# Three more waits a sample on TensorE, ahead of the projection of v

## The diff under test

The projection of v gets a wait of its own for the tile that it reads, by block: t0_copied for block 0, t_copied of block 0 for block 1, crT_loaded for block 2. That is one more wait instruction in each of 192 calls, three a sample. A sample had 765 instructions on TensorE and has 768.

```diff
             def project_v(slot, n, l):
+                if l == 0:
+                    pe.wait_ge(t0_copied, n + 1)
+                elif l == 1:
+                    pe.wait_ge(t_copied[0], n + 1)
+                else:
+                    pe.wait_ge(crT_loaded[n % 2], 16 * (n // 2 + 1))
                 y2_free(slot)
                 src = (cT, xT[(slot - 1) % 2], crT[n % 2])[l]
                 for t in range(KT):
```

## What the kernel has to compute

```python
# block 0: cross attention on the modulated context
q = mod(ln(x)) @ Wq + bq;  k, v = split(mod(ln(ctx)) @ Wkv + bkv)
x = x + softmax(q k^T / 4) v @ Wp + bp
# block 1: self attention on x, gated
q, k, v = split((ln(x) * (1 + sc_sa) + sh_sa) @ qkv_w + qkv_b)
x = x + g_sa * (softmax(q k^T / 4) v @ sa_proj_w + sa_proj_b)
# block 2: cross attention, keys and values from the plain context
q = ln(x) @ q_w + q_b;  k, v = split(ctx @ kv_w + kv_b)
x = x + softmax(q k^T / 4) v @ ca_proj_w + ca_proj_b
# MLP
x = x + g_ff * (gelu((ln(x) * (1 + sc_ff) + sh_ff) @ fc1_w + fc1_b) @ fc2_w + fc2_b)
```

## The kernel as it stood

| what | value |
|---|---|
| time, median of three | 1943.92 us (1942.79 to 1945.93) |
| profiled execution: time and span | 1947.02 us and 1945.2 us |
| mean granted clock of TensorE | 0.978 |
| TensorE matmul busy | 1854.3 us, 95% of the span, 23754 instructions |
| VectorE busy | 1470.6 us, 76% |
| ScalarE busy | 1272.8 us, 65% |
| GpSimd busy | 581.0 us, 30% |
| chain that ended last: TensorE, issue, DMA, VectorE | 89%, 3%, 2%, 2% |
| idle of TensorE before the scores at L813, "issue" | 19.7 us in 23 pieces, the longest 1.4 us |

### Its profile

How to read it: one execution, slowest core, us unless ns; L and a number is a source line. 1 busy time by engine, 2 the same in 40 slices (tenths; PEclk the granted TensorE clock), 3 DMA queues, 4 the chain that set the end, 5 groups by cost and what they waited for, 6 DMA issues and landing times.

```text
span 1945.2 us, 60904 instructions
## 1 busy us (share of the span) xinstructions
PE 1854.3 (95%) x23754; PEld 1586.6 (82%) x23754; DVE 1470.6 (76%) x2584; ACT 1272.8 (65%) x2687; POOL 581.0 (30%) x988
## 2 busy tenths in 40 slices
PE   5689999999999999999999999999999999999986
PEld 5578888888888888888888888888888888888865
DVE  3477887888788778877878887777777777777652
ACT  2356767776676767667676766766666766666643
POOL 2233333333333233333333333333233233233210
PEclk8789999999999999999999999999999999999988
DMA  6333333333333333333333333333333333333210
GB/s 215 102 116 109 115 104 107 111 113 102 107 119 100 107 110 113 104 105 115 104 108 110 109 109 106 113 102 104 115 98 103 110 104 103 113 102 99 90 42 25
DMA packets 205564, 206.40 MB, mean 106 GB/s; under 512 B 50976, under 2 KB 188128, under 8 KB 205152
## 3 DMA queue, kind: packets, MB, share of 16 engines
q1 hardware_dynamic: 191664, 172.85, 29.3%
q0 software_dynamic: 13616, 29.65, 4.4%
HBM read 69.49 MB, written 11.80 MB: 42 GB/s over the span
## 4 chain that ended last, share of the span: by engine, by line
PE 89%; issue 3%; DMA 2%; DVE 2%; ACT 1%; POOL 0%; SPq 0%; ACTq 0%; DVEq 0%; POOLq 0%
PE ps_y L828 19%; PE ps_y L899 13%; PE ps_y L909 12%; PE ps_x L855 10%; PE ps_y L883 9%; PE ps_y L843 8%; PE ps_y L836 8%; PE ps_x L813 6%; PE ps_y L872 2%; DMA qp<-q 2%; PE ps_y L865 1%; DVE nm L662 1%; DVE rsum L654 0%; SPq L344 0%; ACT prob L554 0%
## 5 line engine op out<-in xcount | busy, mean ns | idle before, releaser
L662 DVE TENSOR_REDUCE nm<-ps_x 128x16 f32<-128x2048 f32 x192 | 439.9, 2291 | 112.4 <-PE ps_x L813 112.3
L554 ACT ACTIVATE prob<-ps_x 128x1024 f32<-128x1024 f32 x384 | 372.4, 1022 | 212.8 <-PE ps_x L855 212.8
L654 DVE RECIPROCAL rsum<-o_sum 128x256 f32<-128x256 f32 x192 | 334.8, 1744 | 19.2 <-DMA o_sum<-att 19.2
L485 POOL DMA_DIRECT2D o_sum<-att x192 | 110.8, 577 | 707.5 <-ACT o_sum L564 694.3
L546 ACT ACTIVATE q<-ps_y,cols 128x128 f32<-128x128 f32 x384 | 120.4, 365 | 246.4 <-PE ps_y L828 246.4
L899 PE MATMUL ps_y<-mlpT,w_fc 128*128 128x128 f32 x2048 | 264.1, 284 | 0.9 <-ACT mlpT L508 0.9
L899 PEld LDWEIGHTS ps_y<-mlpT,w_fc 128*128 128x128 f32 x2048 | 246.6, 197 | 9.5 <-ACT mlpT L508 1.3
L855 PEld LDWEIGHTS ps_x<-qp,kp 17*128 17x128 f32 x6144 | 192.8, 189 | 70.7 <-issue 70.6
L909 PE MATMUL ps_y<-w_fc,hT 128*128 128x256 f32 x1024 | 248.0, 386 | 1.9 <-ACT hT L572 1.5
L855 PE MATMUL ps_x<-qp,kp 17*128 17x128 f32 x6144 | 229.8, 287 | 6.4 <-issue 3.3
L828 PE MATMUL ps_y<-xT,w_q 128*128 128x128 f32 x1536 | 225.9, 291 | 3.6 <-ACT cT L508 2.6
(11 more groups left out here) (86 smaller groups left out, 2753.3 us busy)
## 6 DMA issues: line engine op xcount, KB each, us to landing
gate<-gates_scratch SPq DMA_DIRECT2D x64, 512.0 KB, 3.9
qp<-q SPq DMA_DIRECT2D x192, 128.0 KB, 2.5
kp<-k SPq DMA_DIRECT2D x192, 128.0 KB, 2.3
o_sum<-att POOLq DMA_DIRECT2D x384, 64.0 KB, 2.0
qp<-q SPq DMA_DIRECT2D x192, 112.0 KB, 2.8
kp<-k SPq DMA_DIRECT2D x192, 112.0 KB, 2.2
x_in<-in_x SPq DMA_DIRECT2D x64, 128.0 KB, 2.1
c_in<-in_ctx SPq DMA_DIRECT2D x64, 128.0 KB, 2.3
```

Source lines behind the costliest of these rows:

```text
L554: nc.scalar.activation(prob[:, :, 2 * e:2 * e + 2, :], x_of[:, :, 2 * e:2 * e + 2, :], ACT.Exp, scale=SCALE).then_inc(done[l], 1)
L654: nc.vector.reciprocal(flat(rsum[:, :, :]), o_and_sum[:, 1, :]).then_inc(sum_inverted[l], 1)
L662: nc.vector.tensor_reduce(nm[slot % 2][:, 0:H].rearrange("p (c g) -> p g c", g=G), x_of, AX.X, ALU.max, negate=True).then_inc(max_done[l], 1)
```

## Measured

New time over old: 0.9915, so faster.

The changed kernel takes 1926.42 us (median of five, 1924.68 to 1933.87) against 1943.92 us before (1941.51 to 1945.93); the ratio is 0.9915 with a 95% interval of 0.9897 to 0.9933. The change makes the kernel 17.5 us faster, though it only adds instructions.

The account below looks back on a forecast made before the run. The prediction took TensorE to bound the kernel where the change acts. From 1943.92 us, 15 us saved on the late train less about 3 us of waits, taken as 12 us, gave 1932 us, range 1921 to 1962 us.

Parts of the forecast that it names:

- The waits themselves should cost almost nothing: Ahead of the projection of v: 192 new waits, already met, at 0 to 0.02 us each, at most 4 us.
- A packet was taken to hold 256 instructions: TensorE's program: 192 packets for 64 samples, 255 instructions each at 765 a sample, so probably 256; 768 fixes the borders.
- The train of fifteen waits: Scores, 1362.50 to 1771.52 us: fetches disturb a transfer TensorE waits for; fifteen pieces of 0.99 us, 15 us saved.
- The saving: Whole kernel: 15 us from the late train not forming, less about 3 us of waits, taken as 12 us.
- The strongest way to the other side: Packet borders freeze at a bad place, the other 49 samples also pay 0.99 us, about 1992 us; chance of slower 0.23.

## Afterwards

### Why the prediction was right

The cause of the gain is where TensorE's program packets fall. The packets hold 256 instructions. With 765 instructions a sample, their borders creep through the schedule, and for fifteen samples late in the run a packet lay on the transfer of the padded keys in the one slot of three that has no time to spare; each of these samples waited about 1 us ahead of its scores, 14.4 us in sum. Over the run of the kernel before, 92 of SyncE's issues of transfers took over 0.8 us, and such a packet was under way during all 92; in the changed kernel 3 did. With 768 the borders stand still, at a harmless place. Putting the three waits ahead of another step, the transposes of the normalized rows, gave the same gain (1925.41 us against 1948.85 us on that chip). Keeping the waits where they are, and shifting the program once by 96 instructions, took 1985.57 us on the same chip, with the wait in every sample. Six more instructions a sample instead of three, by the same waits, took 1951.98 us there, the whole gain lost.

- "The waits themselves should cost almost nothing": right. A quiet sample took 28.23 us before and 28.24 us after. The prediction still set 3 us aside for them; the measured cost is nothing that can be seen.
- A packet was taken to hold 256 instructions, from 192 packets for 64 samples: right. Kernels with 768 a sample have the wait in every sample or, but for a few single ones, in none; kernels with 765 and 771 have it in trains. The Trainium skill, page "Advanced Engine Details and Errata", section "ISA Cache", states lines of 16KB for 256 instructions; the trace agrees, with 192 packets of 16384 bytes.
- The train of fifteen waits was put down to a fetch that disturbs a transfer: right. The prediction didn't name the transfer. In fourteen of the fifteen samples it is the first transfer of the keys, in one the second. In the first sample of the train its issue on SyncE took 1.61 us in place of 0.54 us while the packet was under way; the scores followed 1.74 us after the last of the four issues in either kernel.
- The saving was forecast at 12 us and measured at 17.5 us. The train was sized well (15 us, measured 14.4 us in the profiled execution). What was mis-sized is the rest: 3 us taken off for waits that cost nothing, and nothing counted for the single waits and the start. These terms can be read only from the two profiled executions, which differ by 22.3 us and not by 17.5 us, one execution of each kernel. Up to the end of the wait behind the pause of 3.29 us that both kernels have near 1300 us (1334.16 us before, 1327.93 us after) the new kernel was already 6.2 us ahead. Of these 2.6 us are four single waits between 764 and 1219 us before, each with a packet on a transfer of the keys, against one after (3.14 us and 0.52 us); the other 3.6 us lie in the first 170 us (the scores at 170.41 us before stand at 166.77 us after). Why the start is shorter wasn't taken apart, and the last 1.7 us of the 22.3 us weren't traced.
- The strongest way to the other side was that the borders freeze at a bad place, for 1992 us, which is 48 us more than before. It exists, at a somewhat smaller price: the program shifted by 96 instructions took 1985.57 us, 36.7 us more than the kernel before on that chip, of which some 5 us are the added instructions at the start. That the change doesn't do this is luck of its place. Count TensorE's instructions ahead of the transposed scores of the slot without MLP work, modulo 256: the change stands at 74, and the wait came at counts from 150 to 192 in every kernel that went there, in each sample but one, which lay under the pause of 3.29 us. The prediction argued this from the first samples of the kernel before, which were quiet.

Open is why SyncE's issue instruction is held while a packet is under way: the records show the two together, time and again, and not the part of the DMA path where they meet. A page of the Trainium skill bears on it, "DMA: Bandwidth & Descriptors", under "Arbitration": an engine of the DMA serves its queues in turn and drains a whole packet, there a group of descriptors, before it switches. No run here shows that.

### What to carry to other kernels

In an unrolled program, look at where the packets of an engine's own instructions fall among the transfers that its critical step waits for, above all when waits without a named releaser come once a sample for a while and then stop. A gain from a few harmless instructions may be a gain of alignment: add them elsewhere, and shift the whole program once, before you credit them. Such a gain is lost with the next edit that changes the count; slack between the transfer and its reader should hold. It wasn't built here, but in the two longer slots of the kernel before 55 issues of the keys took over 0.8 us between 170 and 1860 us, and the scores behind them didn't wait.

### What was not expected of the hardware

- One packet of 16384 bytes, under way for 0.88 to 1.84 us in the kernel before, stretched SyncE's issue of a transfer from 0.54 us to as much as 2.18 us. No issue over 0.8 us of the kernel before is without one, 92 of 92.
- By the same count of instructions, modulo 256, the wait came in each sample from 192 to 150 where the borders fall (765 a sample) and from 147 to 210 where they rise (771 a sample): a sixth to a quarter of the places. These are single executions, and the upper end isn't sharp: in the kernel before single samples waited at 207, 228, 243 and 255 too. Why the two differ is open.
- A wait that is met is recorded at 51 ns and costs nothing that can be seen between running matmuls. Where nothing else ran on TensorE, ahead of its first matmul, 96 of them took from 0.88 to 11.35 us and 128 from 0.88 to 14.79 us, 109 ns each. They moved the first matmul by only 4.7 and 8.1 us, because without them it waits for VectorE until 6.7 us.
